# A one-core vision transformer block: the first two loads in four slices each, and two warm-up products in place of three

**Trace summary.** The page is one execution under the profiler, slowest core; times in us unless marked ns, Lnnn a source line. Parts: engine busy times, 40 slices in busy tenths (PEclk is TensorE's granted clock), DMA queues, the critical chain, the costliest instruction groups (busy, mean ns, idle before and its releaser), DMA issues.

```text
span 170.2 us, 3344 instructions
## 1 busy us (share of the span) xinstructions
PE 158.2 (93%) x1320; PEld 139.9 (82%) x1320; DVE 77.3 (45%) x278; ACT 62.3 (37%) x171; POOL 10.6 (6%) x23
## 2 busy tenths in 40 slices
PE   6799999899978989999799999999999999999970
PEld 4688877687867777789689999999998899999940
DVE  0038788966979788876740111101035320202250
ACT  1102473465553445057147233333413125150030
POOL 3143111000000000120300000000000000000000
PEclk9999999999999999999999999999999999999998
DMA  5999999500000000000000558393924000000012
GB/s 153 405 381 428 429 422 420 248 4 0 6 0 4 0 4 2 0 0 4 0 0 0 200 166 377 98 399 83 410 64 187 0 0 0 4 0 0 0 60 90
DMA packets 5551, 21.47 MB, mean 126 GB/s; under 512 B 960, under 2 KB 2208, under 8 KB 3488
## 3 DMA queue, kind: packets, MB, share of 16 engines
q1 hardware_dynamic: 4672, 20.02, 30.3%
q10 hardware_dynamic: 864, 1.25, 2.3%
HBM read 20.64 MB, written 0.62 MB: 125 GB/s over the span
## 4 chain that ended last, share of the span: by engine, by line
PE 79%; DVE 12%; DMA 2%; ACT 2%; issue 2%
PE bank L837 79%; DVE pr L515 2%; DMA wls<-wl_dram 2%; DVE mx L508 2%; DVE stat L443 1%; DVE ys L538 1%; DVE km L502 1%; ACT pr L327 1%; DVE h L437 1%; DVE mv L448 0%; DVE rs L532 0%; DVE ve L453 0%; ACT pT L311 0%; ACT kf L303 0%; DVE lall L657 0%
## 5 line engine op out<-in xcount | busy, mean ns | idle before, releaser
L403 ACT ACTIVATE km<-bank,b1s 128x160 f32<-128x160 f32 (+2 forms) x72 | 26.9, 379 | 42.5 <-PE bank L837 38.3
L837 PE MATMUL bank<-tokT,w1s 128*128 128x160 f32 (+2 forms) x288 | 40.4, 294 | 0.0
L837 PEld LDWEIGHTS bank<-tokT,w1s 128*128 128x128 f32 x288 | 38.3, 190 | 0.2
L837 PE MATMUL bank<-km,w2s 128*128 128x160 f32 x256 | 36.1, 300 | 0.0
L837 PEld LDWEIGHTS bank<-km,w2s 128*128 128x128 f32 x256 | 35.1, 190 | 0.5 <-issue 0.4
L805 DVE TENSOR_SCALAR xps<-bank,b2s 128x150 f32<-128x150 f32 x16 | 6.0, 373 | 56.7 <-PE bank L837 56.7
L837 PE MATMUL bank<-wls,xps 128*114 128x256 f32 (+1 forms) x72 | 18.1, 410 | 1.0 <-DMA wls<-wl_dram 1.0
L837 PEld LDWEIGHTS bank<-wls,xps 128*114 128x114 f32 (+1 forms) x72 | 12.9, 185 | 5.5 <-DMA xps<-xp_dram 1.7
L327 ACT ACTIVATE pr<-pr 128x608 f32<-128x608 f32 x8 | 5.7, 710 | 10.9 <-DVE pr L515 10.9
L272 ACT ACTIVATE lnv<-ve 114x1 f32<-114x1 f32 (+1 forms) x12 | 2.4, 202 | 18.1 <-DVE ve L453 18.0
L837 PE MATMUL bank<-bds,shared 128*114 128x128 f32 x64 | 8.9, 282 | 0.0
(11 more groups left out here) (92 smaller groups left out, 182.2 us busy)
## 6 DMA issues: line engine op xcount, KB each, us to landing
w1s<-w_dram SPq DMA_DIRECT2D x8, 1024.0 KB, 8.1
w2s<-w_dram SPq DMA_DIRECT2D x8, 1024.0 KB, 8.0
xps<-xp_dram SPq DMA_DIRECT2D x4, 342.0 KB, 7.7
wls<-wl_dram SPq DMA_DIRECT2D x3, 256.0 KB, 4.7
out_dram<-hb SPq DMA_DIRECT2D x5, 114.0 KB
xps<-xp_dram ACTq DMA_DIRECT2D x1, 342.0 KB, 4.1
const<-consts_dram ACTq DMA_DIRECT2D x1, 303.5 KB, 6.4
wus<-wu_dram SPq DMA_DIRECT2D x1, 256.0 KB, 8.1
```

What stands on the lines that cost most here:

```text
L403: nc.scalar.activation(gT[:, e % 2, c, a:b], bank[F1_BANK[i % 4]][:, 0:b - a], ACT.Gelu, bias=b1s[:, e * NH + c:e * NH + c + 1]).then_inc( ...
L837: return nc.tensor.matmul(out_, lhsT, rhs, start=start, stop=stop, **kw)
```

**Timings so far.**

- median of 3 runs: 171.76 us (171.17 to 172.31)
- profiled execution, span: 170.2 us
- PE busy: 158.2 us (93%), 1320 matmuls
- DVE busy: 77.3 us (45%)
- ACT busy: 62.3 us (37%)
- DMA, mean over the span: 126 GB/s

**Computes.**

```python
h = patches(x) @ W_lin.T + b_lin                      # 16 images, 36 patches of 768 values, D = 256
h = concat([class_token, h]) + position_embeddings
h = concat([cls_tok, h])                              # 38 tokens per image, 608 in all
h = h + attention(layernorm(h))                       # causal, 16 heads of 16, then Wu, bu
h = h + experts(layernorm(h))                         # 8 experts, hidden 1024; each takes its 10 best tokens
```

**Patch.** The first load of x (`xps` of group 0) and the load of the patch weights (`wls`) are each split along the contraction into slices 0, 1, 2 to 3 and 4 to 5, each with a semaphore of its own. Before, x came in one transfer and the weights in three. The products of group 0 wait for the slices they use. The warm-up has two products, not three.

```diff
-WARM, WARM_UP = 256, 3
+WARM, WARM_UP = 256, 2
+K_PARTS = ((0, 1), (1, 2), (2, 4), (4, 6))
...
-        in_wl = [sem(f"in_wl{i}") for i in range(3)]
+        in_wl = [sem(f"in_wl{i}") for i in range(len(K_PARTS))]
+        in_x0 = [sem(f"in_x0_{i}") for i in range(len(K_PARTS))]
...
         def _(sp):
-            for i in range(3):
-                sp.dma_start(wls[:, 2 * i:2 * i + 2, :], wl[:, 2 * i:2 * i + 2, :]).then_inc(in_wl[i], 16)
+            for i, (a, b) in enumerate(K_PARTS):
+                sp.dma_start(wls[:, a:b, :], wl[:, a:b, :]).then_inc(in_wl[i], 16)
...
         def _(act):
-            act.dma_start(xps[:, 0:KF * rows(0)], xp[:, 0:KF * rows(0)]).then_inc(in_xp[0], 16)
+            for i, (a, b) in enumerate(K_PARTS):
+                act.dma_start(xps[:, GT * a:GT * b], xp[:, GT * a:GT * b]).then_inc(in_x0[i], 16)
...
             def patches(g):
                 n = rows(g)
-                pe.wait_ge(in_xp[g], 16)
+                if g >= 1:
+                    pe.wait_ge(in_xp[g], 16)
...
                 for k in range(KF):
-                    if g == 0 and k % 2 == 0:
-                        pe.wait_ge(in_wl[k // 2], 16)
+                    for i, (a, b) in enumerate(K_PARTS):
+                        if g == 0 and k == a:
+                            pe.wait_ge(in_x0[i], 16)
+                            pe.wait_ge(in_wl[i], 16)
```

**After the run.** Slower: a run takes 0.6% more time than it did.

The changed kernel took 173.1 us (172.2 to 174.38, 20 runs) against 172.1 us for the kernel before in the same comparison (171.06 to 173.01, 20 runs). The ratio is 1.006, interval 1.004 to 1.008: about 1.0 us slower, where 1.3 us less was forecast. The profiled execution has a span of 170.4 us and was the quickest of the 20, so it shows the lower end of the loss. Ratios here leave out runs that took over 1.5% more than the quickest of their kernel, and they are not the quotients of the two medians.

The account below looks back on a forecast made before the run. The prediction took TensorE (93% busy) to bound the kernel almost throughout; starting the second patch group near 8.5 us, not 9.78, saves 1.3 us: 171.76 - 1.3, about 170.4 us, range 169.4 to 171.4.

Parts of the forecast that it names:

- The first product can start near 3.8 us: TensorE's first product needs one x and one wls slice, not 598 KB: about 1 us less than 5.11 us.
- The first group then ends at 8.1 to 8.8 us: TensorE's first patch group ends near 8.8 us with fast spacing at 8.7, or 8.1 if sooner; before, about 9.78.
- x of group 1 bounds the second group, and lands near 8.0: x of group 1 lands perhaps at 8.0 us, not 8.75; second group starts near 8.5, not 9.78: 1.3 us saved.
- Later groups follow TensorE and nothing gives the gain back: After the second group, TensorE's idle time on VectorE is small, so the 1.3 us saved stays.
- The strongest way to no gain: Slow slices and a warm-up gap keep slow spacing beyond 9.5 us; row constants, issued 1.4 us later, hold first addition: 171.9 us.

**Why the prediction was wrong.**

The prediction put the changed kernel at 170.4 us, 1.3 us less than before; it took 173.1 us, 1.0 us more than the kernel before in the same comparison.

The main cause of the 1.0 us: x of the first group went out as four transfers instead of one on ScalarE's queue, ahead of the two row tables and the bias row. The bias row landed at 13.1 us instead of 11.0. GpSimd's additions of it then fell on VectorE's first normalization and held it: in two profiles of the changed kernel the operation that writes `rstd` took 0.46 us, not 0.16, and the one that first writes `nt` took 0.34 and 0.70 us, not 0.21. TensorE's first transposes, which wait for the normalization, began at 15.11 and 15.51 us, against 14.74 before. Everything behind them ran in step: the last addition of the kernel began at 165.24 and 165.64 us, against 164.82. These 0.4 and 0.8 us are what two profiled executions, of 172.2 and 172.8 us, show of a timed difference of 1.0.

Three tests bear this out. With every transfer of the change kept, but zeros added in place of the tables and the bias row, so that nothing waited for them, the kernel took 171.86 us, ratio 0.9993 to the kernel before (0.9961 to 1.0025), against 173.1 us and 1.006 (1.004 to 1.008) for the change. The same edit on the kernel before moved nothing (ratio 0.9996). With x back in one transfer, and the rest of the change kept, it took 172.18 us, ratio 1.0008 (0.9974 to 1.0043). The first test takes away the wait for the tables too; that this wait cost nothing in the changed kernel is read from its profiles, where VectorE's second addition began at 12.38 and 12.42 us, against 12.35 before.

- **The first product can start near 3.8 us: earlier, as said, but the number does not follow from its sum.** One microsecond less than 5.11 is 4.1, not 3.8. It started at 3.48 us in one profile of the changed kernel and at 3.32 in the other.
- **The first group then ends at 8.1 to 8.8 us: wrong, and here the gain was lost.** The count ran all six products on from the first and gave the later slices no landing time. The third slice of the weights landed at 6.09 us; in the kernel before it had landed at 5.9, when TensorE did not need it until 6.92. Cutting the first pieces smaller brought it no earlier, and the lower rate of the DMA is not what held it: with x in one transfer and 358 GB/s from 4 to 6 us (294 in the changed kernel) it still landed at about 6.0. TensorE idled until 6.23, and the fifth instruction started about 0.9 us later than the spacing of 0.43 us would have had it. The instructions then stood 0.43 us apart up to about 9.4 us instead of 8.7, which took about 0.6 us more. With nothing waiting for the tables, VectorE's first addition, which then waits for this group alone, began at 9.78 us, against 9.76 in the kernel before. The 1.6 us won at the first product were given back in full within the group.
- **x of group 1 bounds the second group, and lands near 8.0: not reached in the changed kernel.** It landed at 8.45 us (8.75 before), earlier as reasoned, but the first group was not done by then. With the idle time of TensorE filled by one more product of the zeroed tile, the second group did start behind it, at 8.41 us.
- **Later groups follow TensorE and nothing gives the gain back: wrong, and here the sign turned.** The extra issues were counted as a small cost, and the bias row behind them got no term. It was issued at 5.02 us, not 3.19: the three extra issues ahead of it are 1.5 us, and ScalarE's issues of the two constant tables in between took 0.68 and 0.70 us, not 0.45 and 0.57. It spent 8.1 us on its way, not 7.8. The later groups did follow TensorE, as said, but from a start that VectorE's first normalization had put 0.4 and 0.8 us later.
- **The strongest way to no gain, slow spacing (0.43 us) to beyond 9.5 us and late row tables, then 171.9 us: most of it came, and it is not what made the kernel slower.** The slow spacing lasted to 9.4. The second table was issued 1.47 us later (3.10 against 1.63) and also spent 6.2 us on its way instead of 4.9, so it landed 2.8 us later. Before, the tables were summed at 7.3 us, 2.5 us ahead of need; the delay was larger than that slack, and VectorE's first addition came 0.5 and 1.0 us late. But VectorE had idle time behind it, until TensorE finished the second group. The wait for the tables is on the chain of work that ended last only in profiles in which TensorE's fast spacing (0.21 us) came early, as in the one with its idle time filled.

The Trainium skill, "SBUF — State Buffer", section "SBUF: two separate sides", says that VectorE and GpSimd share one pair of ports, held for a whole instruction by whoever comes first; a VectorE operation with two inputs in SBUF needs it while GpSimd reads SBUF. By that rule `rstd`, which has two such inputs, must end just behind GpSimd's addition, and the trace agrees: 14.61 behind 14.59, and 15.01 behind 14.99 in the second profile.

What came out otherwise in the tests: narrow rows of x (456 and 912 bytes) were suspected, but four transfers of wide rows (2,736 bytes) had the second table land even later, after 7.0 us on its way, with the same 295 GB/s. With the bias row moved ahead of the constants `rstd` took 0.16 us again, but the constants were late in turn, GpSimd's additions fell on the next operation, `xn` (0.81 us for 0.41), and the kernel took 172.92 us. The shorter warm-up is not the cause: with x whole and two warm-up products the loss was gone, and with x cut and three products the kernel took 172.71 us, ratio 1.0031 (0.9996 to 1.0065), not told apart from either side. A lower granted clock is not the cause either: among the runs with 0.994 or more the changed kernel took 172.94 us (5 runs) and the kernel before 171.89 (23 runs). Left open: the kernel before took 170.9 to 171.2 us in 7 of 31 runs, the changed kernel in none of 30 less than 172.2, and no such quick run of the kernel before was traced, so how much of the difference lies in the moment of the fast spacing is not shown. No edit let the bias row alone come in time, with the tables still late.

**What to carry to other kernels.**

When a load is cut into pieces so that the first product may start earlier, follow every transfer behind it on the same queue, to the last: each piece took 0.45 us to issue, the tables with 2.5 us of slack came 2.8 us later, and the bias row, for which neither TensorE nor VectorE waited, did the harm. An early first piece is worth little if the later pieces of the same stage land when they did before. And of two late helpers the one that waits visibly need not be the one that costs: look whether the engine that waited for it sits idle afterwards, and whether the other's work now falls on a moment when both want the same port.

**What the runs showed of the hardware that was not expected.**

- **Nearly the same opening can get the fast spacing at quite different moments.** Three profiles with the change's loads and two warm-up products (the changed kernel twice, and with the table waits removed) went from 0.43 to 0.21 us near 9.2 to 9.4 us, while TensorE had worked without a break from 6.2 or 6.3. A fourth, with only the bias row's transfer moved, worked slowly to 5.3 us, sat idle for 1.46 us, and was fast as soon as it went on at 6.73. With the third warm-up product the step came at about 4.1 us, with the gap between slices filled at about 6.5. Both of those profiles were the quickest of their kernel's runs, whose medians lay 1.5 us higher, so one profile does not tell where a kernel usually stands. The granted clock in the profile's rows showed 1.00 throughout these stretches; at 256 columns in two instructions a product, the spacings differ by the factor two that lies between 1.2 and 2.4 GHz. The Trainium skill, "TensorE: Matmul & The Clock Gate", section "Part 1: The HAM clock gate (the "warmup" mystery)", says that the number of slow products differs from run to run of one kernel. The two profiles of the changed kernel do not show it, since both took the step near 9.4 us; the fourth profile above, whose TensorE program is the same and whose step came earlier, fits it.
- **The granted clock can dip in mid-kernel.** In the profiled run with the bias row moved (173.96 us) two slices of the page read 7 and 8, and TensorE's stretch of 315 instructions took 44.86 us instead of the 43.22 of the other profiles:

```profile
PEclk9999999999999999999789999999999999999996
```

That is 1.6 us, more than the whole effect of the change, so the spans of two single profiles do not tell what the change is worth.
- **Four transfers of x in place of one went with a lower rate of the DMA.** From 2 to 6 us it moved 265 GB/s in the changed kernel against 318 with x in one transfer and the weights still in four, and 326 before, with a busy share of 0.94 against 1.02 and 0.90:

```profile
2.00:6.00 4.00, 3.29 (x7) 1.54 (x6) 0.00 (x0) 0.32 (x1) 0.00 (x0) 1.00 0.94 265
```

The last three columns are the granted clock, the busy share of the DMA engines and GB/s. Whether the count of transfers or their being in flight together does it was not tried.
